# Delta-rule attention on eight cores: blocks turned straight out of PSUM, a second solution split by the first pass's merges, and 25 taps on TensorE

## The diff under test

It does five things. VectorE transposes the diagonal blocks of 16 straight out of PSUM, four transposes of 32 partitions a pass, where ScalarE had copied them to SBUF first for one transpose of 128 partitions. The second pass's k is scaled (now on GpSimd), turned back and multiplied before the first merge. The second pass's solution is cut in three parts, with the predicated copies of levels 0 and 1 of the first pass between them. All 25 taps of one chunk go to TensorE, so that VectorE has 39 taps where it had 48, and GpSimd makes 25 scaled identities where it made 16. The lists of q, v and mask steps are reordered around this, and ScalarE places three of eight pieces of a solution where it placed four. The diff, cut to its core:

```diff
-PE_TAPS = 16
+OWN_TAPS = 16
-                            for k in range(PE_TAPS):
-                                do(pool.tensor_scalar(tapw[:, k, :], ident[:, :], midw[:, 0, k:k + 1], None, ALU.mult), lag=1)
+                            for k in range(KM):
+                                do(pool.tensor_scalar(tap_of(k), ident[:, :], midw[:, 0, k:k + 1], None, ALU.mult), lag=1)
...
+                SPOTS = [(q, u_) for q in range(P // QD) for u_ in range(2)]
-                others = [(0, c, k, KL, localw) for k in range(KL) for c in range(ND)] + [(1, 0, k, KM, midw) for k in range(PE_TAPS, KM)]
+                others = [(0, c, k, KL, localw) for k in range(KL) for c in range(ND)]
...
  TensorE's list
                         turn_k(0)
                         turn_k(1)
-                        mid_taps(range(0, 2))
+                        turn_q()
+                        mid_taps(range(0, 4))
                         turn_back_k(0)
-                        mid_taps(range(2, 4))
+                        mid_taps(range(4, 6))
                         products_of(0, False, gp)
-                        turn_q()
-                        mid_taps(range(4, 10))
+                        mid_taps(range(6, 14))
+                        turn_back_k(1)
+                        mid_taps(range(14, 20))
                         turn_v(0)
-                        mid_taps(range(10, PE_TAPS))
-                        turn_v(1)
+                        mid_taps(range(20, KM))
+                        products_of(1, False, gp)
                         for n in range(NL):
                             for j in range(NJ):
                                 products(0, n, j)
                                 turn_T(0, n, j)
-                            if n == 0:
-                                turn_back_k(1)
-                            if n == 1:
-                                turn_back_q()
+                            if n == 2:
+                                products_of(1, True, kqm)
                             for j in range(NJ):
                                 corrections(0, n, j)
+                            if n == 0:
+                                turn_v(1)
                             if n == 1:
-                                products_of(1, False, gp)
-                        products_of(1, True, kqm)
+                                turn_back_q()
                         turn_all(0)
...
  ScalarE's list
                         for own in range(2):
                             for j in range(NJ):
                                 take_k(own, j)
+                        for j in range(NJ):
+                            take_q(j)
                         take_back_k(0)
-                        blocks_out(0)
                         for j in range(NJ):
                             take_kk(0, j)
                         for j in range(NJ):
-                            take_q(j)
-                        for j in range(NJ):
                             take_v(0, j)
                         place(0)
+                        take_back_k(1)
                         take_taps()
                         for n in range(NL):
                             for j in range(NJ):
                                 take_T(0, n, j)
-                            if n == 0:
-                                for j in range(NJ):
-                                    take_v(1, j)
-                            if n == 2:
-                                blocks_out(1)
                             for j in range(NJ):
                                 take_P(0, n, j)
                                 take_U(0, n, j)
                             if n == 0:
-                                take_back_k(1)
+                                for j in range(NJ):
+                                    take_kk(1, j)
+                                for j in range(NJ):
+                                    take_v(1, j)
...
-                        for j in range(NJ):
-                            take_kk(1, j)
                         take_all(0)
                         place(1)
...
  take_back_k, ScalarE, also writes -kn of the second pass (GpSimd did)
+                                if own:
+                                    act.wait_ge(t0d, 5)
+                                    act.wait_ge(t0, 3)
+                                    do(act.activation(U[:, duo(1, j), 2:4, :]..., by_tile(bank(1, j, 0)), ACT.Copy, scale=-1.0), bn_own, lag=1)
...
  VectorE: solve
-                            dve.wait_ge(ex_r, 4 * (own + 1))
-                            do(dve.transpose(O, Y))
+                            dve.wait_ge(gp, of_pair(own, NJ - 1))
+                            for q in range(P // QD):
+                                rows_ = slice(QD * q, QD * q + QD)
+                                kk = PS[rows_, NB * own:NB * own + NB, :].rearrange("p b (g n) -> p (b g) n", n=P)[:, :, QD * q:QD * q + QD]
+                                do(dve.transpose(O[rows_, :], kk.rearrange("p i (u c) -> p c u i", u=2)), ex_r, lag=1 if q < P // QD - 1 else 0)
...
+                                if s == 4:
+                                    yield
                                 do(dve.tensor_reduce(X_[:, 0:n * s * s], ...))
+                                if s == 8:
+                                    yield
...
-                            for q in range(2, 4):
-                                for u_ in range(2):
+                            for q, u_ in SPOTS[3:]:
...
  VectorE's list
                         for j in range(NJ):
                             minus_back(j)
+                        for j in range(NJ):
+                            sum_squares(2, j)
                         factors(1)
-                        solve(0)
-                        scale_k(1)
-                        for j in range(NJ):
-                            sum_squares(2, j)
-                        factors(2)
-                        unit_blocks(1)
+                        for _ in solve(0):
+                            pass
+                        unit_blocks(1)
+                        second = solve(1)
+                        next(second)
+                        for j in range(NJ):
+                            grow(0, 0, j)
+                        next(second)
+                        for j in range(NJ):
+                            grow(0, 1, j)
+                        for _ in second:
+                            pass
                         conv(2)
-                        for n in range(NL):
-                            if n < ND_L:
-                                conv(0 if n == 0 else 4)
-                                for j in range(NJ):
-                                    grow(0, n, j)
-                            else:
-                                solve(1)
-                                mask_kq(0)
-                                mask_kq(1)
+                        mask_kq(0)
+                        mask_kq(1)
                         for n in range(NL):
-                            conv((4, 6, 6)[n])
+                            conv((5, 10, 8)[n])
```

More of the change, by code:

```diff
@@ L336, in delta_attention, with tap_of @@
                 ss = sb("ss", [P, 2, 4, NB * 2 * H], F32, sQ)
-                tapw = T_own[:, :, :].rearrange("p t n -> p (t n)").rearrange("p (k n) -> p k n", k=PE_TAPS)
+                def tap_of(k):
+                    if k < OWN_TAPS:
+                        return T_own[:, :, :].rearrange("p t n -> p (t n)")[:, k * P:(k + 1) * P]
+                    b, i = divmod(k - OWN_TAPS, 4)
+                    return O4[:, b, i // 2, i % 2 * P:(i % 2 + 1) * P]
                 u = [W_pre[:, t, :] if t < NB else O4[:, t - NB, 2, :] for t in range(NT)]
@@ L691, in mid_taps @@
                             for k in ks:
-                                m = pe.matmul(PS[:, TAP_BANK, :], tapw[:, k, :], window(0, k, KM), start=k == 0, stop=k == PE_TAPS - 1)
-                                if k == PE_TAPS - 1:
+                                m = pe.matmul(PS[:, TAP_BANK, :], tap_of(k), window(0, k, KM), start=k == 0, stop=k == KM - 1)
+                                if k == KM - 1:
                                     m.then_inc(tp_p, 1)
@@ L718, in products_of @@
                                 pe.wait_ge(bn_own if own else bn_c, j + 1)
+                                if with_q:
+                                    pe.wait_ge(bq_c, j + 1)
+                                else:
+                                    pe.wait_ge(qtc, NJ)
                                 if own:
[L720 to L723, removed]
+                                    pe.wait_ge(tp_c, 1)
                                 for i in range(2):
@@ L927, in take_taps @@
                             do(act.activation(branch[:, 1, 0, :], PS[:, TAP_BANK, :], ACT.Copy), tp_c, lag=1)
[L929 to L937, removed]
                         def place(own):
@@ L942, in place @@
```

(35 more changed lines are left out.)

35 lines of the change are left out of this document (13 added, 22 removed).

## What the kernel has to compute

```python
T = -einsum('bhnid,bhnjd->bhnij', kbc, kc)      # kbc = k * beta, chunks
T = where(tri_strict, T, 0.0)
for i in range(1, c):
    T = T.at[..., i, :i].add(einsum('bhnj,bhnji->bhni', T[..., i, :], T[..., :, :i]))
T = T + eye(c)                                  # the inverse of a unit triangle
u, w = T @ vc, T @ kbc
def step(S, inp):
    qi, ki, ui, wi = inp
    attn = where(mask_incl, qi @ ki.T, 0.0)
    u_i = ui - wi @ S
    o_i = qi @ S + attn @ u_i
    return S + ki.T @ u_i, o_i
# beside it: local = causal depthwise conv of v, 7 taps; mid = the same, 25 taps
```

## Where the time went without the edit

| | |
|---|---|
| time, median of 3 runs | 505.73 us (504.22 to 505.85) |
| the profiled execution: time, span | 507.69 us, 505.9 us |
| granted TensorE clock of that core | 0.873 of full speed |
| busy: TensorE, VectorE, ScalarE, GpSimd | 410.0, 314.8, 226.4, 63.7 us |
| chain that ended last, share of the span | TensorE 32%, VectorE 13%, ScalarE 6% |
| spans of the cores | 498.8 to 505.9 us |

### One profiled run, no edit

One profiled execution on the slowest core, in us unless ns is written; L12 is line 12 of the kernel. 1 busy time (PEld: TensorE's weight loads), 2 busy tenths in 40 slices (PEclk: granted clock), 3 DMA queues, 4 the chain that ended last, 5 costly groups with the idle time before them and its releaser, 6 DMA issues.

```text
span 505.9 us, 6724 instructions; the slowest of 8 cores (498.8 to 505.9 us)
## 1 busy us (share of the span) xinstructions
PE 410.0 (81%) x2185; PEld 318.4 (63%) x2185; DVE 314.8 (62%) x866; ACT 226.4 (45%) x610; POOL 63.7 (13%) x79
## 2 busy tenths in 40 slices
PE   3994969679866979968799879899999888895850
PEld 2463549569856637855577438587888778774520
DVE  0586596574988575483767898728420535577656
ACT  1566667755722322424477545222211554980200
POOL 7800018031004620001001100000000000001000
PEclk9987999869995975787979999999999987999595
DMA  8700000000005016666000050500000000000001
GB/s 194 243 8 3 0 0 2 1 1 1 1 1 166 0 31 118 189 104 169 1 2 0 2 166 2 165 1 1 0 1 0 1 1 2 0 2 0 1 0 41
DMA packets 22851, 20.51 MB, mean 41 GB/s; under 512 B 10523, under 2 KB 21304, under 8 KB 22304
## 3 DMA queue, kind: packets, MB, share of 16 engines
q1 hardware_dynamic: 22656, 20.04, 15.0%
q0 software_dynamic: 160, 0.04, 0.2%
HBM read 19.51 MB, written 0.56 MB: 40 GB/s over the span
## 4 chain that ended last, share of the span: by engine, by line
PE 32%; DVE 13%; ACT 6%; issue 3%; ACTq 0%; DVEq 0%
PE PS L2183 6%; PE PS L2190 6%; PE PS L1711 4%; ACT sc L1721 3%; PE PS L1693 2%; PE PS L2271 2%; PE PS L2147 2%; PE PS L2648 2%; DVE sc L1757 1%; PE PS L2263 1%; PE PS L301 1%; PE PS L1824 1%; PE PS L1702 1%; PE PS L1986 1%; PE PS L2161 1%
## 5 line engine op out<-in xcount | busy, mean ns | idle before, releaser
L2183 PE MATMUL PS<-bias,bk 128*128 128x256 f32 x128 | 34.2, 394 | 1.5 <-ACT bias L307 1.5
L2190 PE MATMUL PS<-bv,xvw 128*128 128x256 f32 x128 | 33.7, 390 | 0.0
L2224 ACT ACTIVATE xvw<-PS 128x256 f32<-128x256 f32 x32 | 12.3, 384 | 43.1 <-PE PS L2183 43.0
L2183 PEld LDWEIGHTS PS<-bias,bk 128*128 128x128 f32 x128 | 24.8, 197 | 5.4 <-ACT bias L307 2.0
L1721 ACT ACTIVATE sc<-PS,minus_max,rq 128x78 f32<-128x78 f32 x64 | 25.7, 433 | 5.6 <-DVE minus_max L1750 5.5
L2190 PEld LDWEIGHTS PS<-bv,xvw 128*128 128x128 f32 x128 | 25.1, 196 | 3.7
L2540 POOL TENSOR_TENSOR resid<-xa,bet 128x512 f32<-128x512 f32 x2 | 2.5, 1264 | 177.7 <-DVE xa L259 177.7
L1167 DVE SCALAR_TENSOR_TENSOR branch<-ywq,midw,branch 128x512 f32<-128x512 f32 x33 | 23.2, 745 | 0.2
L1711 PE MATMUL PS<-xvw,pT 128*128 128x256 f32 x80 | 20.4, 409 | 0.2 <-ACT pT L1729 0.2
L1711 PE MATMUL PS<-O,pT 128*128 128x256 f32 x80 | 18.3, 380 | 0.2 <-ACT pT L1729 0.2
L1711 PEld LDWEIGHTS PS<-xvw,pT 128*128 128x128 f32 x80 | 15.9, 205 | 3.4 <-issue 1.2
(11 more groups left out here) (481 smaller groups left out, 1054.3 us busy)
## 6 DMA issues: line engine op xcount, KB each, us to landing
bk<-in_L_xattn_Wkv SPq DMA_DIRECT2D x1, 2048.0 KB
bv<-in_L_attn_k SPq DMA_DIRECT2D x1, 2048.0 KB, 12.9
bk<-in_L_attn_kT SPq DMA_DIRECT2D x1, 2048.0 KB, 9.1
bv<-in_L_attn_v SPq DMA_DIRECT2D x1, 2048.0 KB, 11.4
bias<-biasrow SPq DMA_DIRECT2D x16, 77.0 KB, 4.5
ywq<-in_L_ffn_w1T SPq DMA_DIRECT2D x1, 1024.0 KB, 5.8
ywo<-in_L_ffn_w2T SPq DMA_DIRECT2D x1, 1024.0 KB, 9.6
ywq<-in_L_xattn_Wq SPq DMA_DIRECT2D x1, 1024.0 KB, 6.3
```

The lines of the kernel that those rows point to most:

```text
L2183: m = pe.matmul(PS[:, 4 + k % 2, 0:W], bk[:, c, n * P:(n + 1) * P], xsT[:, c, half * W:(half + 1) * W], start=c == 0, stop=c == ND - 1)
L2190: m = pe.matmul(PS[:, 6 * half + i, 0:D], gl[:, k % 3, i * P:(i + 1) * P], bv[:, n, :], start=n == 0, stop=n == BC - 1)
L2224: do(act.activation(gl[:, k % 3, :], PS[:, 4 + k % 2, 0:W], ACT.Gelu), b_g)
```

## Expected

Between 45 and 182 us, the chain through the second solution, then VectorE's convolution taps, were taken as bounds. Gains of 7 + 7.8, less 1.3, made 13.5 us, so 492.2 us, range 486.5 to 499.5.

## Measured

Change in run time: -3.0%.

The changed kernel takes 490.08 us (median, 489.43 to 490.21) against 505.26 us before on the same chip: ratio 0.9699, 95% interval 0.9679 to 0.9719, or 15.2 us less.

The account below looks back on a forecast made before the run.

Parts of the forecast that it names:

- The second solution inside the first pass's merges lets the second pass start 7 us earlier: Between the passes: no 4.2 us copy or 9 us solution remains; second pass's first product near 102.5, 7 us gained.
- The first pass starts its merges about 2 us late: Ahead of the first merge: second pass's block products and ScalarE's copies queue first; four transposes at 0.7 us save little.
- Its levels lose 1 to 2 us to VectorE: First pass's merge levels: another 1 to 2 us lost where VectorE is still in the second solution.
- Fewer taps and taps in VectorE's gaps make the wait of 6.8 us vanish: Before the turned branches: nine taps fewer at 0.67 us, more in earlier gaps, remove TensorE's wait, 6.8 us gained.
- 1 us more as the state update is no longer queued behind sums: Behind VectorE's last taps: the state update no longer queues behind sums, gaining 1 us more.
- The 1.3 us: Deduction from the summed gain for nine taps that GpSimd builds beside VectorE and for new queueing: 1.3 us.
- The later stages just shift: Stages behind the delta-rule attention: they only move earlier, with no gain or loss counted.
- The strongest way to the other side: Split solution and early products delay first-pass merge levels; denser matmuls lower the clock behind: 510 us; chance of slower 0.04.

Follow-up runs that it names:

- taps and counts: Kernel before with all 25 taps of the chunk on TensorE and VectorE's taps between second-pass merges raised from 4, 6, 6 to 5, 10, 8: 494.53 us, ratio 0.98.
- the old order with blocks, taps and counts: Kernel before with blocks straight out of PSUM, 25 taps on TensorE and 5, 10, 8 VectorE taps between second-pass merges; no early preparation or split: 489.54 us, ratio 0.9733.

## Afterwards

### Why the time came out near the forecast, and which steps missed

The forecast was 492.2 us, 13.5 us less than before; measured were 490.08 us, 15.2 us less. The outcome has two causes, and they nearly add up to it. First, VectorE no longer makes TensorE wait ahead of the turned branches. With nine of the convolutions' taps moved to TensorE, and seven of those left moved from the end into VectorE's waits between the second pass's merges, the old kernel fell from 504.4 to 494.5 us. It takes both moves, as far as the runs show: the nine taps by themselves gave 503.9 us, and the full change with the nine taps put back on VectorE, the seven still moved, took 501.1 us. Second, VectorE turns the blocks of 16 straight out of PSUM: this alone gave 499.5 us, 0.9914 of before, and on top of taps and counts it brought 494.5 to 489.5 us. That last kernel had the old order throughout and reached the time of the full change, so preparing the second pass early and splitting its solution added nothing that can be measured.

Places in the stretch are given below in us from TensorE's first transpose of k, as the median of the eight cores. A pass merges its blocks in three levels, 0 to 2, and the features are what TensorE turns where the stretch ends.

**"The second solution inside the first pass's merges lets the second pass start 7 us earlier": failed in its cause and in its size.** The second pass's first product came 4.3 us earlier (65.2 to 60.9 us). With the blocks out of PSUM alone and the solution left in level 2 it came 7.2 us earlier. The 9 us of solution was never the whole obstacle: once ScalarE's 4.2 us copy is gone, in the old order with taps and counts, the solution, begun at 90.0 us of the trace, is in T_own at 103.3, and ScalarE, behind the first pass's turned T, gets to its own pieces at 103.2. A solution ready at 98.5, as in the change, waits for the same place in ScalarE's list, at 103.7. The prediction saw that queue and still credited the gain to the early solution. Against that old order the new one gains 2.8 us between the first merge and the second pass (29.2 to 26.4) and loses 2.4 ahead of the first merge (32.1 to 34.5).

**"The first pass starts its merges about 2 us late": undersized.** It started 5.1 us late. The prediction named the second pass's products and copies ahead of it, and gave the nine taps on TensorE no time. The timeline lists 50 matmuls for 25 taps, so a tap costs 0.87 us at 0.43 each, and the nine cost 7.8 us on TensorE. Either obstacle is enough. In the old order the taps show: the first merge comes at 27.2 us without them and at 32.1 with. In the new order it comes at 34.3 us with the nine taps left out and at 34.5 with them, since ScalarE's list puts the placement, four copies of the second pass's k and the branch ahead, with TensorE's block products behind. The four transposes out of PSUM took 2.95 us, 0.74 each, as the prediction estimated.

**"Its levels lose 1 to 2 us to VectorE": too much, with the split.** Levels 0 and 1 took 13.4 us in the changed kernel, 13.0 in the old order with blocks, taps and counts, and 14.6 before, where part of level 0 ran at the lower clock (one core each). Without the split the loss is real: with the solution in one piece TensorE waited 7.24 us for the level 0 copy and the kernel took 498.8 us, in one execution.

**"Fewer taps and taps in VectorE's gaps make the wait of 6.8 us vanish": right.** The branches are turned with no wait. From the second pass's first product to the branches it took 45.0 us before and 36.6 after, 8.4 us less. The 1.6 us above the wait are a clock that the prediction left out: on the slowest cores the second pass's level 0 took 7.5 us before, with a granted clock of 0.52 from 109.6 to 115.5 us, and 5.3 us after, at 1.00 from 105.9 to 111.5.

**"1 us more as the state update is no longer queued behind sums": wrong in its reason, and mis-sized.** The update is still queued there: VectorE does two sums of 1.21 us each between its last tap and the update, and TensorE waits 1.06 us for it where it waited 1.01. Yet from the turned branches to the features it took 26.9 us before and 22.6 after, 4.3 us less. That is TensorE's granted clock. Before, from 155 to 165 us, and after, from 142 to 152, the same list of work starts like this (stretch, its length, busy time and instructions of TensorE, weight loads, VectorE, ScalarE and GpSimd, granted clock, DMA share, GB/s):

```profile
155.00:165.00 10.00, 8.99 (x42) 8.62 (x42) 7.38 (x12) 3.63 (x8) 5.86 (x6) 0.50 0.70 210
```

```profile
142.00:152.00 10.00, 8.41 (x63) 7.05 (x62) 7.45 (x12) 5.98 (x13) 7.52 (x8) 1.00 0.66 210
```

That is 1.2 GHz after a wait of 6.79 us, and 2.4 GHz where the wait is gone. The Trainium skill, TensorE: Matmul & The Clock Gate, "What's actually happening", says that "the default state is throttled, and activity releases the throttle"; the traces here agree, 0.50 against 1.00. It is also part of why the nine taps alone gained little, although they cut the wait from 6.8 to 1.3 us: behind the 1.3 us, and the 1.9 us that followed it, the clock still came down to a mean of 0.69 over 10 us, and from the branches to the features it took 25.9 us. With the seven taps moved as well it took 22.0. The other part lies behind the features, as said below.

**Luck in the sum.** At the features the changed kernel was 17.0 us ahead in the profiles: 4.3 to the second pass, 8.4 to the branches, 4.3 to the features, where the prediction had 7, 6.8 and 1. One term was 2.7 us too large and two were 4.9 us too small; behind the features some 3.8 us were lost again, which the sum left out. The near hit at 15.2 us comes of these offsetting each other. The 1.3 us that it took off for the nine identities on GpSimd and for new queueing weren't measured by themselves.

**"The later stages just shift": not quite.** The strongest way to the other side was a lower clock in the stages behind. Something of the kind is in the traces, though small. Half of the cores of before's profiled execution are unusually long (505.4 to 505.9 us), so the other half is the measure: for the same work behind the features it took 319.2 us, and the changed kernel's cores 323.0 (medians), at granted clocks of 0.88 and 0.87 in one core of each. The nine taps alone brought the features 4.7 us earlier, lost 3.7 us behind them (322.9 us), and so gained about 1 us in the mean core (499.5 to 498.5) and 0.5 in the slowest (504.5 to 503.9). With the seven taps moved as well the stages behind took 319.0 us, which is 3.9 of the 9.4 us between those two kernels. Denser work on TensorE doesn't explain this by itself, as that kernel is the one with fewer waits. What sets the clock there stays open.

**The rest.** What the new counts would do in the old order without the nine taps was not tried.

### What to carry to other kernels

Before moving a long computation earlier, look at what stands in front of it and at who takes its result: here the copy of 4.2 us in front could be dropped, and the taker's list decided the rest, so an early, split solution gained nothing over a late, whole one. Don't price a wait of TensorE by its length alone, for what remains of it can still bring the clock down. Changes can be worth little one by one and much together: the nine taps moved off VectorE brought 0.5 us alone and 11.0 us beside the other changes. Compare the stages that a change doesn't touch core by core, since their clock can differ and hide some us of a gain. And matmuls put where TensorE would idle can be free, which leaving them out shows at once.

### What the runs showed of the hardware

- Four transposes of 32 partitions by 512 elements, out of PSUM with a stride, took 2.95 us together, 0.74 each; one of 128 partitions by 512 in SBUF took 0.71 us. A quarter of the partitions did not make it shorter; what the source in PSUM costs isn't separated from that.
- An f32 matmul of 512 columns stands as two in the trace: 0.87 us for the pair at full clock.
- Waits of 1.32 us and 1.89 us, with 1.1 us of transposes between them, were followed by a mean clock of 0.69 over 10 us. The length of a gap alone doesn't tell: in the changed kernel gaps of 0.74 and 2.91 us around 2.0 us of transposes, at the border of the passes, left the clock at 1.00 in seven cores (106 to 112 us), while in the eighth it was 0.76.
- The same 32 block products took 2.06 us behind taps and 3.79 us behind 7.22 us of idle time.
- The same work of some 320 us behind the features took 317.5 us at a mean granted clock of 0.89, 319.1 at 0.88 and 323.0 at 0.87, in single cores of three kernels.
